# Attention and gated linear layer in one kernel: when ScalarE's Silu table is loaded, and new orders on all engines

## The chip, the cores and the metric

The kernel runs on the 8 cores of one Trainium2 chip; a die holds four of them. Each core has TensorE (PE, matrix products into PSUM), VectorE (DVE), ScalarE (ACT, activations, which read a table of functions), GpSimd (POOL) and a queue for transfers (SP). The metric is device time in microseconds of the slowest core. There is no traffic between the cores.

## The reference

```python
x = x + xattn(layernorm(x), ctx, mask)     # x, ctx: (4, 512, 512); no softmax:
#   scale = 448 / max|a|; q(a) = float8_e4m3(a * scale) / scale, for both operands
#   xattn = einsum('bmk,bkn->bmn', q(layernorm(x)), q(ctx)) + mask
x = x + ffn(layernorm(x))                  # over the 4 positions l, batch = 512
# ffn(x): x = silu(x_prev * w0 + x * w1)
#   q = silu(x @ Wq); k = x @ Wk; v = x @ Wv; g = x @ Wg     (16 heads)
#   q, k = rotary(q), rotary(k)
#   logits = v . router (2 ways); argmax gives one of two groups per head;
#   scores = softmax; q weighted by score / (count so far), k by the choice
#   o = tril(q k^T / sqrt(16)) v ; o normalised per head (mean, variance)
#   out = (silu(g) * o) @ Wout
```

The first part needs two maxima over the whole input (of the normalised x and of ctx) before anything can be quantised.

## The kernel before

Each core owns 64 of the 512 rows of each of the 4 positions: two tiles of 128 rows (positions 0 and 1, positions 2 and 3). Every core reads all of x and ctx to get the two maxima; that is the first 37 us. All orders are written by hand: each engine runs a list of calls at the end of its section, and semaphores tie them together.

**Rounding.** Tile 0 of x is rounded by GpSimd, tile 1 by VectorE (`round_up`, `round_down`). TensorE turns it (`turn_own`, through `ps_xq`), ScalarE copies it out of PSUM (`take_own`). The context is split in three parts of fp8 for each position l: z (ScalarE, `ctx_z_round`), a and c (VectorE, `ctx_a_round`, `ctx_c_round`). `attend((0, 1), "zac")` and `attend((2, 3), "zac")` multiply each part for two positions into `ps_x`, bank 0 or 1. Of z the kernel writes

```python
nc.scalar.activation(ctx_z[:, l, :], craw[:, l, :], ACT.Identity, scale=sc[:, 0:1],
                     saturate=True).then_inc(s_ctx_z, 1)
```

**Weights of v.** `centre_wv(u)`, eight units on TensorE, combine Wv with the centring of heads and the router; `take_wv(u)` evacuates them on ScalarE.

**Second normalisation.** `add_x1(t)` adds the attention to x and takes mean and variance (`bn_stats`, `bn_aggr`) on VectorE, GpSimd raises to the power -1/2 (`ln2`), `normalise(t)` writes xn, `turn_x1(t)` turns it (`xnT`, banks 4 and 5). `silu_first` makes y of position 0 from it on ScalarE; `tap_here`, `convolve` and `silu_y` make the others.

**Projections.** `project_qk(l)`, `project_v(l)`, `project_g(l)`, 16 passes each on TensorE; `take_qk`, `take_v`, `take_g` on ScalarE. `turn(l)` is the rotation on VectorE: two products and their sum. `choices`, `count_*` and `claims` on GpSimd find which heads go which way; `share_of`, `pick`, `weigh` on VectorE make the output o(l) of position l; `square_o`, `head_squares`, `head_powers` its variance per head (the last by root and reciprocal); `gate` and `norm` make z(l), `turn_z` and `take_zT` turn it. `project_rows` multiplies positions 0 and 1 with Wout, `project_halves(2)` and `(3)` the last two; `add_rows`, `add_halves` add x1, and SP stores.

Three activations of one column write results that nobody reads:

```python
nc.scalar.activation(table_warm[:, 0:1], mhalf[:, 0:1], ACT.Identity, scale=mhalf[:, 0:1], saturate=True)  # L214
nc.scalar.activation(silu_warm[:, :], mhalf[:, 0:1], ACT.Silu)                                              # L328
nc.scalar.activation(root_warm[:, :], half[:, :], ACT.Sqrt)                                                 # L355
```

`keep_warm` and `keep_on` are matmuls whose results nobody reads either.

Of the kernel before, what the change touches and what calls it, by code (L numbers as in the profile page):

```python
# [10 lines left out]
def xattn_ffn_kernel(nc: bass.Bass, x, ctx, mask, w_qk, w_v_turned, w_g, w_o, w_taps, w_routes, c_ident, c_centre,  # L11
# [5 lines left out]
    ACT = mybir.ActivationFunctionType  # L17
# [4 lines left out]
    K = D // P  # L22
# [21 lines left out]
    with ExitStack() as es:  # L44
        def sb(name, shape, dt=f32):
            return es.enter_context(nc.sbuf_tensor(name, shape, dt))

        def sem(name):
            return es.enter_context(nc.semaphore(name))
# [32 lines left out]
        xqT = sb("xqT", [P, 3, OWN, K * P], bf16)  # L82
        xm, x1 = sb("xm", [P, OWN, D]), sb("x1", [P, OWN, D])
        ln2 = sb("ln2", [P, OWN, 2])
        xn = sb("xn", [P, OWN, D])
        conv = sb("conv", [P, OWN, K, P])
        y = sb("y", [P, OWN, K, P])
# [27 lines left out]
        ps_x = bank[0], bank[1]  # L115
        ps_amax_x, ps_amax_c = bank[6], bank[7]
        ps_mask = bank[4], bank[5]
        ps_xq = bank[4], bank[5]
        ps_wv = bank[2], bank[3], bank[6], bank[7]
        ps_spare = bank[5]  # L120
        ps_t = bank[4], bank[5]
# [31 lines left out]
        s_maskB, s_mask, s_xm, s_AO = sem("s_maskB"), sem("s_mask"), sem("s_xm"), sem("s_AO")  # L153
        s_centred, s_W, s_wve = sem("s_centred"), sem("s_W"), sem("s_wve")
        s_x1, s_var2, s_rstd2, s_xn, s_xnT, s_tap, s_conv = (sem(f"s_{n}") for n in ("x1", "var2", "rstd2", "xn", "xnT", "tap", "conv"))
        s_y = [sem(f"s_y{l}") for l in range(L)]
        s_route, s_cnt, s_same, s_pick, s_weight, s_claim, s_x1h = (
            sem(f"s_{n}") for n in ("route", "cnt", "same", "pick", "weight", "claim", "x1h"))
# [43 lines left out]
        def _(act):  # L202
# [50 lines left out]
            def take_own(t):  # L253
                act.wait_ge(s_xqT, t + 1)
                nc.scalar.activation(xqT[:, 0, t, :], ps_xq[t][:, 0:K * P // 2].bitcast(bf16), ACT.Copy).then_inc(s_xqe, 1)

            def ctx_z_round(l):
                nc.scalar.activation(ctx_z[:, l, :], craw[:, l, :], ACT.Identity, scale=sc[:, 0:1],  # L258
                                     saturate=True).then_inc(s_ctx_z, 1)

            def take_wv(u):
                act.wait_ge(s_W, u + 1)
                nc.scalar.activation(Wv[:, u // 2, u % 2, :], ps_wv[u % 4][:, 0:2 * BLOCK], ACT.Copy).then_inc(s_wve, 1)  # L263
# [29 lines left out]
            def take_v(l):  # L293
# [5 lines left out]
                act.wait_ge(s_route, l + 1)  # L299
                nc.scalar.activation(th[:, l, :], route[:, l, :], ACT.Tanh, scale=0.5).then_inc(s_th, 1)  # L300

            def take_g(l):
                act.wait_ge(s_G, l + 1)
                nc.scalar.activation(sg[:, l, :], ps_g[l][:, 0:HALF], ACT.Silu).then_inc(s_ge, 1)

            def square_o(first, n):
                act.wait_ge(s_o, first + n)
                nc.scalar.activation(osq[:, first:first + n, :], o[:, first:first + n, :], ACT.Square).then_inc(s_osq, n)
# [5 lines left out]
            def take_zT(l):  # L314
                act.wait_ge(s_zT, l + 1)
                nc.scalar.activation(zT[:, l, :], ps_zT[l][:, 0:HALF], ACT.Copy).then_inc(s_zTe, 1)

            take_own(0)
            act.wait_ge(s_sc, 1)
            ctx_z_round(0)  # L320
            ctx_z_round(1)
            ctx_z_round(2)
            for u in range(4):
                take_wv(u)
            ctx_z_round(3)
            take_own(1)
            take_wv(4)
            nc.scalar.activation(silu_warm[:, :], mhalf[:, 0:1], ACT.Silu)  # L328
            silu_first()
            tap_here(0)  # L330
            take_wv(5)
            take_wv(6)
# [1 line left out]
            silu_y(1)  # L334
            take_qk(0)
            take_v(0)
            take_qk(1)
            tap_here(1)
            take_v(1)
# [1 line left out]
            silu_y(2, 2, 4)  # L341
            silu_y(3)
            take_g(0)
            take_qk(2)
            take_v(2)
            square_o(0, 2)
            take_qk(3)
            take_g(1)
            take_v(3)
            square_o(2, 1)  # L350
            take_g(2)
            take_zT(0)
# [9 lines left out]
        def _(dve):  # L362
# [117 lines left out]
            def add_x1(t):  # L480
# [6 lines left out]
                link(nc.vector.bn_aggr(mv[:, t, :], bst[:, t, :]))  # L487
                nc.vector.tensor_scalar(ln2[:, t, 0:1], mv[:, t, 1:2], LN_EPS, None, ALU.add).then_inc(s_var2, 1)  # L488

            def normalise(t):  # L490
                dve.wait_ge(s_rstd2, t + 1)
                nc.vector.tensor_scalar(xn[:, t, :], x1[:, t, :], mv[:, t, 0:1], ln2[:, t, 1:2],
                                        ALU.subtract, ALU.mult).then_inc(s_xn, 1)

# [12 lines left out]
                    if k == K - 1 or t and k % 2:  # L507
                        ins.then_inc(s_conv, 1)

            def turn(l):  # L510
                dve.wait_ge(s_turns, 16)
                dve.wait_ge(s_qe, l + 1)
                groups = raw[:, l, :].rearrange("p (g x j) -> p g x j", x=2, j=HDK // 2)
                cos = turns[:, l, 0, :].unsqueeze(1).broadcast_to([P, 16, HDK])
                sin = turns[:, l, 1, :].rearrange("p (x j) -> p x j", x=2).unsqueeze(1).broadcast_to([P, 16, 2, HDK // 2])
                nc.vector.tensor_tensor(tmp[:, 0, :].rearrange("p (g j) -> p g j", j=HDK),
                                        raw[:, l, :].rearrange("p (g j) -> p g j", j=HDK), cos, ALU.mult)
                link(nc.vector.tensor_tensor(tmp[:, 1, :].rearrange("p (g x j) -> p g x j", x=2, j=HDK // 2),
                                             groups[:, :, ::-1, :], sin, ALU.mult))
                link(nc.vector.tensor_tensor(turned[:, l, :], tmp[:, 0, :], tmp[:, 1, :], ALU.add))  # L520

            def dot(first, n):
# [97 lines left out]
            ctx_c_round(1)  # L620
            out_scale()
            round_up(1)
            round_down(1)
            add_x1(0)
            normalise(0)
            ctx_a_round(2)
            ctx_c_round(2)
# [1 line left out]
            scale_own(1)  # L629
            ctx_a_round(3)  # L630
            ctx_c_round(3)
            turn(0)
            add_x1(1)
            normalise(1)
            turn(1)
            convolve(1)
            dot(0, 2)
            share_of(0, 2)
# [1 line left out]
            pick(1)  # L640
            weigh(0)
            weigh(1)
            turn(2)
            dot(2, 1)
            share_of(2, 1)
            head_squares(0, 2)
            pick(2)
            weigh(2)
            dot(3, 1)
            gate(0, 2)  # L650
            norm(0, 2)
            share_of(3, 1)
            head_squares(2, 1)
            gate(2, 1)
            pick(3)
            weigh(3)
# [10 lines left out]
        def _(pool):  # L667
# [72 lines left out]

            for t in range(OWN):
                pool.wait_ge(s_var2, t + 1)
                nc.gpsimd.tensor_tensor(ln2[:, t, 1:2], ln2[:, t, 0:1], mhalf[:, 0:1], ALU.pow).then_inc(s_rstd2, 1)  # L743
            choices(0, 2)
            count_first_two()
# [7 lines left out]
                nc.gpsimd.tensor_tensor(hrstd[:, those, :], hvar[:, those, :],  # L753
                                        mhalf[:, 0:n * HEADS].rearrange("p (l h) -> p l h", l=n), ALU.pow).then_inc(s_hrstd, 1)

            head_powers(0, 2)
            choices(3, 1)
            count_fourth()
            claims(3)
            head_powers(2, 1)  # L760

        @block.tensor
        def _(pe):
# [17 lines left out]
            def keep_on(n):  # L781

                pe.wait_ge(s_x1, 1)
                for _ in range(n):
                    nc.tensor.matmul(ps_qk[0][:, 0:P], ident16[:, :], ident16[:, :], start=True, stop=True)

            def turn_own(t):
# [15 lines left out]
            def attend(ls, parts):  # L803

                t = ls[0] // 2
                for of in parts:
                    part_, ready, i = {"z": (ctx_z, s_ctx_z, 0), "a": (ctx_a, s_ctx_a, 1), "c": (ctx_c, s_ctx_c, 2)}[of]
                    pe.wait_ge(ready, ls[-1] + 1)
                    pe.wait_ge(s_xqe if of == "z" else s_xqs, t + 1)
                    for k in range(K):  # L810
                        for l in ls:
                            at = slice(k * P + l % 2 * TOK, k * P + (l % 2 + 1) * TOK)
                            ins = nc.tensor.matmul(ps_x[t][rows(l % 2), :], xqT[:, i, t, at], part_[:, l, k * D:(k + 1) * D],  # L813
                                                   start=of == "z" and k == 0, stop=of == "c" and k == K - 1)
                if "c" in parts and ls[-1] % 2:
                    ins.then_inc(s_AO, 1)
# [15 lines left out]

            def turn_x1(t):
                pe.wait_ge(s_xn, t + 1)
                if t == 0:
                    pe.wait_ge(s_xqe, 2)
# [83 lines left out]
            for u in range(4):  # L920
                centre_wv(u)
            attend((0, 1), "zac")
            turn_own(1)
            for u in range(4, 8):
                centre_wv(u)
            keep_on(6)
            turn_x1(0)
            keep_on(5)
            project_qk(0)
            project_v(0)  # L930
            attend((2, 3), "zac")
# [1 line left out]
            project_v(1)  # L933
            turn_x1(1)
            project_g(0)
            project_qk(2)
            project_v(2)
            project_qk(3)
            project_g(1)
            project_v(3)  # L940
            project_g(2)
            project_g(3, (0, 1, 2))
            turn_z(0)
# [1 line left out]
            project_g(3, (3,))  # L945
            project_rows()
            turn_z(2)
            turn_z(3)
            project_halves(2)
            project_halves(3)  # L950
# [62 lines left out]
```

## Time and profile before

| what | value |
|---|---|
| time, median of 3 runs | 91.23 us (91.22 to 91.25) |
| the profiled execution | 90.98 us, slowest span 88.9 us (core 2) |
| busy share of the span, core 2 | PE 63%, DVE 75%, ACT 51%, POOL 32% |
| chain that ended last | PE 25%, DVE 20%, DMA 15%, ACT 15%, POOL 13% |
| largest lines in it | loading X 15%, projections (L849) 14%, z rounds (L258) 9% |

A share of busy time says little here: the stages have different limits. The first 37 us wait for data and maxima, the next 12 for ScalarE and VectorE in turn, then TensorE runs without a break to 73 us, and the rest is a chain across all engines.

### The profile page before, as it was taken

The numbers are of one execution on the slowest core, as the hardware profiler recorded it, in microseconds if no ns is written. First come the engines' busy times: TensorE is split into PE (matmuls) and PEld (weight loads), VectorE is DVE, ScalarE is ACT, GpSimd is POOL, SyncE is SP. The second block draws the span as 40 slices with busy tenths as digits, with TensorE's granted clock in tenths as the row PEclk, the third lists the DMA queues.
The fourth block names the chain that finished last, engine by engine and source line by source line (L and its number), as shares of the span: only waits on it lengthen the run. The fifth ranks groups of instructions, "written<-read, shape, count | busy, mean of one in ns | idle before, by whom it ended". The sixth has DMA issues, their size and how long they took to land.

```text
span 88.9 us, 1363 instructions; the slowest of 8 cores (87.2 to 88.9 us)
## 1 busy us (share of the span) xinstructions
PE 56.1 (63%) x465; PEld 38.8 (44%) x465; DVE 66.6 (75%) x139; ACT 45.2 (51%) x110; POOL 28.4 (32%) x46
## 2 busy tenths in 40 slices
PE   0690000000000999694996899999999999947970
PEld 0210000000000999592485776766788764304530
DVE  1071983899999999699987997879898995974110
ACT  0609099676950066299999950229243326541000
POOL 0002944869200248700001000014134996930000
PEclk9999999999999999999999999999999999998598
DMA  2999999989999999899500000040000000001111
GB/s 33 326 162 294 307 313 332 227 230 402 424 332 241 312 355 286 283 383 354 236 26 0 0 7 0 20 98 0 0 7 0 0 0 0 0 0 62 64 59 59
DMA packets 3640, 13.85 MB, mean 156 GB/s; under 512 B 817, under 2 KB 1457, under 8 KB 2481
## 3 DMA queue, kind: packets, MB, share of 16 engines
q1 hardware_dynamic: 3344, 13.69, 48.0%
q10 hardware_dynamic: 290, 0.08, 0.5%
q8 instruction: 4, 0.07, 0.3%
q14 instruction: 2, 0.02, 0.0%
HBM read 12.98 MB, written 0.52 MB: 152 GB/s over the span
## 4 chain that ended last, share of the span: by engine, by line
PE 25%; DVE 20%; DMA 15%; ACT 15%; POOL 13%; issue 4%; POOLq 3%; SPq 1%; DVEq 0%
DMA X<-in_x 15%; PE bank L849 14%; ACT ctx_z L258 9%; DVE xmax L381 8%; PE bank L916 6%; POOL hrstd L753 4%; DVE cmax L387 4%; POOLq L44 3%; PE bank L813 3%; DVE hvar L584 2%; ACT Wv L263 2%; DVE bst L394 1%; POOL xq L694 1%; POOL val L693 1%; SPq L170 1%
## 5 line engine op out<-in xcount | busy, mean ns | idle before, releaser
L773 PE MATMUL bank<-ident,rmax 128*128 128x128 f32 x2 | 0.8, 486 | 22.1 <-DVE rmax L431 22.1
L235 ACT ACTIVATE squares<-X,nmean 128x512 f32<-128x512 f32 x16 | 11.1, 714 | 6.1 <-DVE nmean L399 6.0
L773 PEld LDWEIGHTS bank<-ident,rmax 128*128 128x128 f32 x2 | 0.5, 310 | 23.8 <-issue 23.8
L381 DVE TENSOR_REDUCE xmax<-squares 128x2 f32<-128x1024 f32 x8 | 9.5, 1207 | 0.3 <-ACT squares L235 0.3
L387 DVE TENSOR_REDUCE cmax<-craw 128x1 f32<-128x1024 f32 x8 | 9.3, 1208 | 0.0
L394 DVE BATCH_NORM_STATS2 bst<-X 128x6 f32<-128x512 f32 x6 | 3.9, 686 | 6.5 <-DMA X<-in_x 6.5
L849 PE MATMUL bank<-Wqk,y 128*64 128x256 f32 x64 | 7.7, 381 | 0.6 <-ACT y L271 0.6
L849 PE MATMUL bank<-Wv,y 128*64 128x264 f32 x64 | 7.9, 386 | 0.0
L779 PE MATMUL bank<-ident 128*128 128x128 bf16 x98 | 7.8, 257 | 0.0
L258 ACT ACTIVATE ctx_z<-craw,sc 128x2048 fp8e4<-128x2048 f32 x4 | 7.8, 1998 | 0.0
L849 PE MATMUL bank<-Wg,y 128*64 128x256 f32 x64 | 7.7, 382 | 0.0
L779 PEld LDWEIGHTS bank<-ident 128*128 128x128 bf16 x98 | 7.7, 120 | 0.1
L743 POOL TENSOR_TENSOR ln<-ln,mhalf 128x1 f32<-128x1 f32 x2 | 1.1, 548 | 19.8 <-DVE ln L488 19.8
L753 POOL TENSOR_TENSOR hrstd<-hvar,mhalf 128x16 f32<-128x16 f32 (+1 forms) x2 | 6.3, 3126 | 0.2
L849 PEld LDWEIGHTS bank<-Wqk,y 128*64 128x64 f32 x64 | 5.3, 137 | 2.2 <-issue 1.0
L685 POOL TENSOR_TENSOR tree<-X 128x512 f32<-128x512 f32 x4 | 5.1, 1270 | 3.7 <-DMA X<-in_x 3.7
L849 PEld LDWEIGHTS bank<-Wv,y 128*64 128x64 f32 x64 | 5.5, 137 | 1.5
L849 PEld LDWEIGHTS bank<-Wg,y 128*64 128x64 f32 x64 | 5.1, 137 | 1.7 <-issue 0.3
L767 PE MATMUL bank<-mask_row,ones 1*64 1x512 f32 x8 | 3.7, 1066 | 3.0 <-DMA mask_row<-in_mask 3.0
L916 PE MATMUL bank<-Wo,X 128*64 128x256 f32 x32 | 5.4, 510 | 0.0
L462 DVE TENSOR_SCALAR ctx_a<-craw,sc 128x2048 fp8e4<-128x2048 f32 x4 | 5.1, 1281 | 0.1
L678 POOL TENSOR_TENSOR xm<-xm,X 128x512 f32<-128x512 f32 x2 | 2.5, 1259 | 8.0 <-ACT xm L241 8.0
(129 smaller groups left out, 122.8 us busy)
## 6 DMA issues: line engine op xcount, KB each, us to landing
X<-in_x SPq DMA_DIRECT2D x3, 1024.0 KB, 13.7
craw<-in_ctx SPq DMA_DIRECT2D x4, 512.0 KB, 22.0
craw<-in_ctx SPq DMA_DIRECT2D x2, 1024.0 KB, 21.6
X<-in_x SPq DMA_DIRECT2D x2, 512.0 KB, 5.7
Wvt<-in_w_v_turned SPq DMA_DIRECT2D x1, 1024.0 KB, 26.3
Wqk<-in_w_qk SPq DMA_DIRECT2D x1, 1024.0 KB, 23.7
Wg<-in_w_g SPq DMA_DIRECT2D x1, 1024.0 KB, 24.9
Wo<-in_w_o SPq DMA_DIRECT2D x1, 1024.0 KB, 26.6
```

The lines of the kernel that those rows point to most:

```text
L235: ins = nc.scalar.activation(squares[:, n % 3, i % PARTS, :], X[:, i, :], ACT.Square, bias=nmean[:, i:i + 1], accum_out=None if c in MOMEN ...
L258: nc.scalar.activation(ctx_z[:, l, :], craw[:, l, :], ACT.Identity, scale=sc[:, 0:1], saturate=True).then_inc(s_ctx_z, 1)
L381: nc.vector.tensor_reduce(xmax[:, c * PARTS:(c + 1) * PARTS], squares[:, n % 3, :, :], AX, ALU.max).then_inc(s_xmax, 1)
L387: return nc.vector.tensor_reduce(cmax[:, h:h + 1], craw[:, h // 2, h % 2 * width:(h % 2 + 1) * width], AX, ALU.max, apply_absolute_value=True)
L394: ins = nc.vector.bn_stats(bst[:, i, :], X[:, c * PARTS + i, :])
L462: nc.vector.tensor_scalar(ctx_a[:, l, :], craw[:, l, :], sc[:, 0:1], 0.5, ALU.mult, ALU.mult, saturate=False).then_inc(s_ctx_a, 1)
L685: link(nc.gpsimd.tensor_tensor(here[:, :, :], X[:, at, 0:D // 2], X[:, at, D // 2:], ALU.add))
L753: nc.gpsimd.tensor_tensor(hrstd[:, those, :], hvar[:, those, :], mhalf[:, 0:n * HEADS].rearrange("p (l h) -> p l h", l=n), ALU.pow).then_i ...
L767: ins = nc.tensor.matmul(ps_mask[l // 2][rows(l % 2), :], ones[:, 0:TOK], mask_row[:, l, :], start=True, stop=True)
L779: nc.tensor.matmul(ps_spare[:, 0:P], ident16[:, :], ident16[:, :], start=True, stop=True)
L849: ins = nc.tensor.matmul(ps[rows(h), 0:width], y[:, l // 2, k, rows(l % 2)], w[:, k, h * width:(h + 1) * width], start=k == 0, stop=k == K ...
L916: ins = nc.tensor.matmul(ps_out[l][rows(c), 0:HALF], zT[:, l, j * P + h * TOK:j * P + (h + 1) * TOK], Wo[:, b, c * HALF:(c + 1) * HALF], s ...
```

## The change

- ScalarE: `silu_warm` stands first in the list, ahead of `take_own(0)`. The z round of position 1 is done in two halves, and `attend` waits for z by halves (`s_ctx_z` counts quarters now). `take_own(1)` stands behind `silu_first`; for that `turn_own(1)` goes to bank 1 and behind `turn_x1(0)`, in the place of five warming matmuls.
- Second tile's x1: the sum comes out of the addition itself, and ScalarE squares (`square_x1`) with the mean as bias; GpSimd adds epsilon.
- `turn(l)` is cut in `turn_products` and `turn_sum`; the sum of position 0 stands behind the addition of x1. `add_x1(0)` goes ahead of `round_down(1)`.
- TensorE projects v of positions 2 and 3 earlier; ScalarE, VectorE and GpSimd follow (`choices(3)` ahead of the powers of heads 0 and 1, `gate` of positions 0 and 1 apart). Three more warming matmuls stand before `turn_z(3)`.

```diff
-        ps_xq = bank[4], bank[5]
+        ps_xq = bank[4], bank[1]
-            def ctx_z_round(l):
-                nc.scalar.activation(ctx_z[:, l, :], craw[:, l, :], ACT.Identity, scale=sc[:, 0:1],
-                                     saturate=True).then_inc(s_ctx_z, 1)
+            def ctx_z_round(l, first=0, end=K):
+                at = slice(first * D, end * D)
+                nc.scalar.activation(ctx_z[:, l, at], craw[:, l, at], ACT.Identity, scale=sc[:, 0:1],
+                                     saturate=True).then_inc(s_ctx_z, end - first)
+            def square_x1():
+                act.wait_ge(s_shift, 1)
+                act.wait_ge(s_x1, 2)
+                nc.scalar.activation(xn[:, 1, :], x1[:, 1, :], ACT.Square, scale=D ** -0.5, bias=x1shift[:, 0:1],
+                                     accum_out=mv[:, 1, 1:2]).then_inc(s_var2, 1)
+            nc.scalar.activation(silu_warm[:, :], mhalf[:, 0:1], ACT.Silu)
             take_own(0)
             act.wait_ge(s_sc, 1)
             ctx_z_round(0)
-            ctx_z_round(1)
+            ctx_z_round(1, 0, 2)
+            ctx_z_round(1, 2, 4)
             ctx_z_round(2)
             for u in range(4):
                 take_wv(u)
             ctx_z_round(3)
+            take_wv(4)
+            silu_first()
             take_own(1)
-            take_wv(4)
-            nc.scalar.activation(silu_warm[:, :], mhalf[:, 0:1], ACT.Silu)
-            silu_first()
             tap_here(0)
...
             take_v(0)
+            square_x1()
             take_qk(1)
...
+            take_v(2)
             take_qk(2)
-            take_v(2)
             square_o(0, 2)
+            take_v(3)
             take_qk(3)
             take_g(1)
-            take_v(3)
             square_o(2, 1)
...
+            def add_x1_summed():
+                dve.wait_ge(s_AO, 2)
+                dve.wait_ge(s_xm, 2)
+                nc.vector.scalar_tensor_tensor(out=x1[:, 1, :], in0=ps_x[1][:, :], scalar=sc[:, 3:4], in1=xm[:, 1, :],
+                                               op0=ALU.mult, op1=ALU.add, accum_out=x1sum[:, :]).then_inc(s_x1, 1)
+                dve.wait_ge(s_x1, 2)
+                nc.vector.tensor_scalar(x1shift[:, 0:1], x1sum[:, :], -(D ** -1.5), None, ALU.mult).then_inc(s_shift, 1)
+                nc.vector.tensor_scalar(mv[:, 1, 0:1], x1sum[:, :], 1.0 / D, None, ALU.mult).then_inc(s_mean2, 1)
...
             round_up(1)
+            add_x1(0)
             round_down(1)
-            add_x1(0)
...
-            turn(0)
-            add_x1(1)
+            turn_products(0)
+            add_x1_summed()
+            turn_sum(0)
             normalise(1)
...
-            turn(2)
-            dot(2, 1)
+            gate(0, 1)
+            turn_products(2)
+            turn_sum(2)
             share_of(2, 1)
             head_squares(0, 2)
+            dot(2, 1)
             pick(2)
             weigh(2)
+            share_of(3, 1)
             dot(3, 1)
-            gate(0, 2)
+            head_squares(2, 1)
+            gate(1, 1)
             norm(0, 2)
-            share_of(3, 1)
-            head_squares(2, 1)
             gate(2, 1)
...
+                if t == 1:
+                    link(nc.gpsimd.tensor_scalar(ln2[:, 1, 0:1], mv[:, 1, 1:2], LN_EPS, None, ALU.add))
...
-            head_powers(0, 2)
             choices(3, 1)
             count_fourth()
+            head_powers(0, 2)
             claims(3)
...
+                        if of == "z" and k % 2 == 0:
+                            pe.wait_ge(ready, ls[-1] * K + k + 2)
...
             attend((0, 1), "zac")
-            turn_own(1)
             for u in range(4, 8):
                 centre_wv(u)
             keep_on(6)
             turn_x1(0)
-            keep_on(5)
+            turn_own(1)
...
             project_g(0)
+            project_v(2)
             project_qk(2)
-            project_v(2)
+            project_v(3)
             project_qk(3)
             project_g(1)
-            project_v(3)
             project_g(2)
...
             turn_z(2)
+            keep_on_late(3)
             turn_z(3)
```

## Rows read from the trace of the kernel before

**Rows 1.** Spans and mean granted clock of two cores.
```profile
core 2: 88.9 us, clock 0.977
core 3: 88.6 us, clock 0.998
```
**Rows 2.** Timeline of ScalarE, core 2: start us, us, engine, line, operation, count.
```profile
2.13 1.28 ACT L214 ACT_TABLE_LOAD   x1 [2.13 <-issue]
...
47.36 1.28 ACT L328 ACT_TABLE_LOAD   x1
...
75.22 1.28 ACT L355 ACT_TABLE_LOAD   x1
```
**Rows 3.** The same timeline, 37 to 49 us; in brackets idle time before it.
```profile
37.30 0.60 ACT L255 ACTIVATE xqT<-bank 128x512 bf16<-128x512 bf16 x1 [2.47 <-PE bank L792]
37.79 5.78 ACT L258 ACTIVATE ctx_z<-craw,sc 128x2048 fp8e4<-128x2048 f32 x3
...
46.92 0.42 ACT L263 ACTIVATE Wv<-bank 128x264 f32<-128x264 f32 x1
...
48.76 0.91 ACT L271 ACTIVATE y<-bank,taps 128x64 f32<-128x64 f32 x4
```
**Rows 4.** Timeline of PE, core 2, 38 to 60 us.
```profile
38.44 2.02 PE L829 MATMUL bank<-centre,Wvt 128*128 128x132 f32 x16
41.73 1.05 PE L813 MATMUL bank<-ctx_z,xqT 128*64 128x512 fp8e4 x8 [1.27 <-ACT ctx_z L258]
...
47.71 0.66 PE L838 MATMUL bank<-ident,xn 128*128 128x128 f32 x4 [0.42 <-DVE xn L492]
...
49.21 1.95 PE L849 MATMUL bank<-Wqk,y 128*64 128x256 f32 x16 [0.56 <-ACT y L271]
...
58.96 0.66 PE L838 MATMUL bank<-ident,xn 128*128 128x128 f32 x4
```
**Rows 5.** Timeline of VectorE, core 2: the two additions of x1.
```profile
43.95 0.69 DVE L445 SCALAR_TENSOR_TENSOR xq<-mag,val 128x512 bf16<-128x512 bf16 x1
44.56 0.74 DVE L483 SCALAR_TENSOR_TENSOR x<-bank,sc,xm 128x512 f32<-128x512 f32 x1
...
55.62 0.75 DVE L483 SCALAR_TENSOR_TENSOR x<-bank,sc,xm 128x512 f32<-128x512 f32 x1 [0.58 <-PE bank L813]
...
58.16 0.55 DVE L492 TENSOR_SCALAR xn<-x,mv,ln 128x512 f32<-128x512 f32 x1 [0.66 <-POOL ln L743]
```
**Rows 6.** Timeline of GpSimd, core 2: the power of tile 1.
```profile
57.58 0.54 POOL L743 TENSOR_TENSOR ln<-ln,mhalf 128x1 f32<-128x1 f32 x1 [10.51 <-DVE ln L488]
```
**Rows 7.** Line L235: ns min/median/max of the reads of sums.
```profile
L235 ACT ACTIVATION_READ_ACCUMULATOR squares<-X,nmean x10: 186/187/188, 14.6 to 25.4; 128x1 f32 x10
```
**Rows 8.** Timeline of PE, core 2, the tail.
```profile
73.54 0.65 PE L892 MATMUL bank<-ident,X 128*128 128x128 f32 x4 [0.20 <-DVE X L601]
...
74.77 3.65 PE L903 MATMUL bank<-Wo,X 128*64 128x512 f32 x16
79.04 0.44 PE L892 MATMUL bank<-ident,X 128*128 128x128 f32 x2 [0.62 <-DVE X L601]
80.47 0.44 PE L892 MATMUL bank<-ident,X 128*128 128x128 f32 x2 [0.99 <-DVE X L601]
80.84 5.36 PE L916 MATMUL bank<-Wo,X 128*64 128x256 f32 x32
```
**Rows 9.** Timeline of PE, core 3, its last group.
```profile
82.25 3.67 PE L916 MATMUL bank<-Wo,X 128*64 128x256 f32 x32
```
**Rows 10.** Timeline of GpSimd, core 2, the tail.
```profile
68.95 3.51 POOL L753 TENSOR_TENSOR hrstd<-hvar,mhalf 128x16 f32<-128x16 f32 x1
72.55 0.26 POOL L714 TENSOR_SCALAR wins<-craw 128x8 f32<-128x8 f32 x1
...
75.72 2.74 POOL L753 TENSOR_TENSOR hrstd<-hvar,mhalf 128x8 f32<-128x8 f32 x1
```
**Rows 11.** Timeline of VectorE, core 2: the products of `weigh(3)`.
```profile
75.70 1.22 DVE L568 TENSOR_TENSOR craw<-craw,coef 128x1024 f32<-128x1024 f32 x1
```

More of the change, by code:

```diff
@@ L84, in xattn_ffn_kernel @@
         ln2 = sb("ln2", [P, OWN, 2])
+        x1sum, x1shift = sb("x1sum", [P, 1]), sb("x1shift", [P, 2])
         xn = sb("xn", [P, OWN, D])
@@ L155, in xattn_ffn_kernel @@
         s_x1, s_var2, s_rstd2, s_xn, s_xnT, s_tap, s_conv = (sem(f"s_{n}") for n in ("x1", "var2", "rstd2", "xn", "xnT", "tap", "conv"))
+        s_shift, s_mean2, s_turn = sem("s_shift"), sem("s_mean2"), sem("s_turn")
         s_y = [sem(f"s_y{l}") for l in range(L)]
@@ L488, in add_x1 @@
                 nc.vector.tensor_scalar(ln2[:, t, 0:1], mv[:, t, 1:2], LN_EPS, None, ALU.add).then_inc(s_var2, 1)
+            def add_x1_summed():
[6 more added lines that the diff above has]
+                nc.vector.tensor_scalar(mv[:, 1, 0:1], x1sum[:, :], 1.0 / D, None, ALU.mult).then_inc(s_mean2, 1)
             def normalise(t):
                 dve.wait_ge(s_rstd2, t + 1)
+                if t == 1:
+                    dve.wait_ge(s_mean2, 1)
                 nc.vector.tensor_scalar(xn[:, t, :], x1[:, t, :], mv[:, t, 0:1], ln2[:, t, 1:2],
@@ L508, in convolve, with turn_products @@
                         ins.then_inc(s_conv, 1)
-            def turn(l):
+            def turn_products(l):
                 dve.wait_ge(s_turns, 16)
@@ L516, in turn, with turn_sum @@
                 nc.vector.tensor_tensor(tmp[:, 0, :].rearrange("p (g j) -> p g j", j=HDK),
-                                        raw[:, l, :].rearrange("p (g j) -> p g j", j=HDK), cos, ALU.mult)
-                link(nc.vector.tensor_tensor(tmp[:, 1, :].rearrange("p (g x j) -> p g x j", x=2, j=HDK // 2),
-                                             groups[:, :, ::-1, :], sin, ALU.mult))
+                                        raw[:, l, :].rearrange("p (g j) -> p g j", j=HDK), cos, ALU.mult).then_inc(s_turn, 1)
+                nc.vector.tensor_tensor(tmp[:, 1, :].rearrange("p (g x j) -> p g x j", x=2, j=HDK // 2),
+                                        groups[:, :, ::-1, :], sin, ALU.mult).then_inc(s_turn, 1)
+            def turn_sum(l):
+                dve.wait_ge(s_turn, 2 * l + 2)
                 link(nc.vector.tensor_tensor(turned[:, l, :], tmp[:, 0, :], tmp[:, 1, :], ALU.add))
@@ L631, in _ @@
             ctx_c_round(3)
-            turn(0)
-            add_x1(1)
+            turn_products(0)
+            add_x1_summed()
+            turn_sum(0)
             normalise(1)
-            turn(1)
+            turn_products(1)
+            turn_sum(1)
             convolve(1)
@@ L742, in _ @@
                 pool.wait_ge(s_var2, t + 1)
+                if t == 1:
+                    link(nc.gpsimd.tensor_scalar(ln2[:, 1, 0:1], mv[:, 1, 1:2], LN_EPS, None, ALU.add))
                 nc.gpsimd.tensor_tensor(ln2[:, t, 1:2], ln2[:, t, 0:1], mhalf[:, 0:1], ALU.pow).then_inc(s_rstd2, 1)
@@ L785, in keep_on, with keep_on_late @@
                     nc.tensor.matmul(ps_qk[0][:, 0:P], ident16[:, :], ident16[:, :], start=True, stop=True)
+            def keep_on_late(n):
+                pe.wait_ge(s_zTe, 1)
+                for _ in range(n):
+                    nc.tensor.matmul(ps_zT[0][:, 0:P], ident16[:, :], ident16[:, :], start=True, stop=True)
             def turn_own(t):
@@ L807, in attend @@
                     part_, ready, i = {"z": (ctx_z, s_ctx_z, 0), "a": (ctx_a, s_ctx_a, 1), "c": (ctx_c, s_ctx_c, 2)}[of]
-                    pe.wait_ge(ready, ls[-1] + 1)
+                    if of != "z":
+                        pe.wait_ge(ready, ls[-1] + 1)
                     pe.wait_ge(s_xqe if of == "z" else s_xqs, t + 1)
                     for k in range(K):
+                        if of == "z" and k % 2 == 0:
+                            pe.wait_ge(ready, ls[-1] * K + k + 2)
                         for l in ls:
@@ L834, in turn_x1 @@
                 pe.wait_ge(s_xn, t + 1)
-                if t == 0:
-                    pe.wait_ge(s_xqe, 2)
                 for k in range(K):
```

## The prediction

> **What bounds the kernel now.** I read the cores' spans first. Core 2 is the slowest, core 3's span is 0.3 us shorter [rows 1], for different reasons: from the middle on, core 3 runs the same sequence 1.42 us later (its last block of matmuls starts at 82.25 us, core 2's at 80.84), while core 2's block takes 5.36 us and core 3's 3.67 for the same 32 matmuls [rows 8, 9]. Core 2 did that block mostly at a granted clock of 0.5, which is 1.2 GHz; its PE had been idle 0.62 and 0.99 us in the 2.05 us before 80.47 [rows 8]. No other core's block was slow. So the time after is core 3's path, unless some core loses clock again. Times below are core 2's; add 1.42 for core 3.
>
> Then the chain of waits and the timelines of each engine. From 37.3 to 49.2 us ScalarE leads: it copies the first tile, rounds the context (z, four rounds; three take 5.78), evacuates Wv, loads a table and makes y [rows 2, 3]; PE starts the 24 blocks of projections at 49.21 [rows 4]. From there PE is nearly always busy to 73.3. The tail is a chain of VectorE and GpSimd with two slow powers (3.51 and 2.74 us) [rows 10], and PE ends it.
>
> **The table of ScalarE, the step that decides.** Before, three loads of 1.28 us: at the start, ahead of `silu_warm` and ahead of `root_warm` [rows 2]. Each of these activations is one column wide, nobody reads its result, and each is of a different kind: a saturated Identity into fp8 (L214), Silu, Sqrt. All four z rounds are saturated Identities and lie before Silu's load. After that load the kernel uses Copy, Abs, Square and Tanh without another, but never a saturated Identity. The change moves `silu_warm` ahead of `take_own(0)`, into an idle time of 2.47 us [rows 3]: that load and its activation (1.28 + 0.20) are hidden. But five z activations now come behind it and Silu again behind them. L214 warms exactly the saturated form though plain Identities and Squares come first, so I take it that this form has a table that Silu's does not hold. Then two loads come back where nothing hides them: one between `take_own(0)` and the first z round, one ahead of `silu_first`. Bounds: 0 and 2 x 1.28.
>
> The trace has the load itself at 1.28 us, and ScalarE going on 0.02 us later (47.36 + 1.28 = 48.64, next at 48.66). The Trainium skill, "ScalarE: Activation LUTs", section "What ACT_TABLE_LOAD costs", adds 1.38 us of draining for each switch, 2.66 together; by that the sum below would be up to 2.8 us higher. The row shows no such drain here, so 1.28 stands.
>
> **Front, step by step.** `take_own(0)` ends at 37.90; load to 39.2. A z round costs 1.89 from start to start; a half lies between a 512-wide activation (0.60 [rows 3]) and that, interpolated 1.05. So z0 39.2 to 41.1, first half of z1 to 42.2, second to 43.3. PE's first two k of z start at 42.3, the others at 43.35; then a and c, 0.86 each by the pitch of z, a, c before (41.73 to an end at 44.5), end at 45.7 against 44.5: +1.2. `add_x1(0)` now stands before `round_down(1)` (0.69), and VectorE would be free at 43.9 [rows 5], but it waits for PE: 45.75. `round_down(1)` falls into the 0.67 us in which VectorE waited for GpSimd's power: free. From the add to the transposes 3.15 us (44.56 to 47.71) [rows 4, 5]: 48.9. The second transpose reaches ScalarE 0.48 us later (as 80.47 to 80.95 in the tail): 49.4. If the second load stands behind that wait, it ends at 50.7, and the first projection, 0.45 us after y starts (48.76 to 49.21), comes at 51.1: **+1.9**. If it stands ahead of the wait, ScalarE reaches it at 48.4 (`take_wv(4)` ended at 47.34, +1.3 -0.47 for the moved `take_own(1)` +0.2 for the halves), y starts at 49.7 and the projections at 50.15: **+0.94**. The only load with a wait (2.13) had its wait long over, so the trace decides nothing. `silu_first` waits on two semaphores; I take the later.
>
> The bank swap lets `turn_own(1)` (0.25) go behind `turn_x1(0)` and the copy behind `silu_first`; the taps come 0.5 later, and the fourth c round ends at about 56.1, just as PE reaches it (51.1 + 5.2 = 56.3): no loss, but no slack.
>
> **The clock.** Before, PE's idle 1.27 us from 40.45 [rows 4] cost nothing on any core; 1.6 us idle in 2.05 halved the clock on one core of eight, and that cost 5.36 - 3.67 = 1.7 [rows 8, 9]. Now PE is idle 40.45 to 42.3 and 42.75 to 43.35, 2.4 of 2.9 us, more than either. I expect the lower level on most cores. It hits a and c (1.7 us at full clock, up to 1.7 more, estimate 1.1 as it comes at any point), and before the projections PE idles again 1.0 and 1.4 us with 0.75 of work between, where some cores lose up to 1.7. For the slowest of eight I take **+1.5**, bounds 0 and 3.4.
>
> **Second tile.** Before, add to xn takes 2.54 us (55.62 to 58.16) [rows 5]. New: add 0.75, reading out the sum (bounds 0.02 and 0.19, the latter ScalarE's read [rows 7]; I take 0.1, between them), shift 0.15, handing over 0.1, Square with its read 0.81, handing over 0.08, GpSimd's added addition 0.28, power 0.54 [rows 6], 0.04: 2.85, 0.3 later. VectorE saves 1.0 us of statistics, but in a wait. The sum of `turn(0)` falls into the wait too; before, it lay in 0.58 us of idle time ahead of the add, so it gains nothing. Transposes of tile 1 were bound by PE, 0.25 us after xn was ready (58.71 to 58.96): loss **0.1**. Behind the Square on ScalarE stand `take_qk(1)` (0.3 later, then `turn(1)`, hidden by xn), the taps and `take_v(1)`; SP's copies of x1 need its sum alone and are used 20 us later.
>
> **Tail.** The projections are the same in number; v of positions 2 and 3 now end 1.75 and 3.5 us earlier. Then `choices(3)` (72.55 before, 1.9 us with the counting) runs at 67.6, ahead of the 3.51 us power, which therefore starts at 69.9 instead of 68.95 and ends at 73.4 [rows 10]. `norm(0, 2)` follows at 73.7 instead of 72.8: `turn_z(0)` at 74.5 instead of 73.54, **+0.9** on PE [rows 8]. The split of `gate(0, 2)` into two costs VectorE 0.1, inside these times. On VectorE, `turn(2)` waits for the later qk: o(2) 0.55 later; but `share_of(3)` no longer waits 1.0, so `weigh(3)` starts at 74.9 instead of 75.70 [rows 11], the second power (from 74.15) ends before it is wanted, and the last norm is done at 79.35 instead of 80.45. PE by then: four transposes, the last block of g, `project_rows` 3.65 [rows 8] end at 79.35, `turn_z(2)`, three warming matmuls (0.2, covered by this same wait), `turn_z(3)` at 79.87, last projections at 80.24 instead of 80.84. **-0.6**, with the 0.1 of the second tile in it. PE has no idle time near the end, so core 2's 1.7 are not lost there again; core 3 never had them.
>
> **Sum.** Core 3: 88.6 + 1.9 - 0.6 + 1.5 = 91.4 us of span, +2.5 to the slowest before. The profiled execution took 90.98, so 93.5; it lay 0.25 under the median of 91.23.
>
> **Rivals.**
> - Two loads, but the second hidden by standing ahead of its wait, or a clock that holds. Both: 88.6 + 0.94 - 0.6 = 88.9, so 91.0. Load hidden and clock lost in attention only: xnT comes at 50.5, +1.75, 91.8. Load exposed and clock held: 88.6 + 1.9 - 0.6, 92.0. For it: nothing in the trace shows a load behind a wait.
> - No load comes back: the saturated Identity is served by Silu's table, so moving `silu_warm` only hides 1.48 us. Then half of z1 is ready at 40.8, c ends at 44.25, y starts with xnT at 47.9 and the projections at 48.35, -0.86. 88.6 - 0.86 - 0.6 = 87.1: 89.2 us, faster. It decides from fewer than one load on the path. A rule speaks for it: the Trainium skill, "ScalarE: Activation LUTs", section "Table sets: the hidden batching unit", says that cheap functions such as copy, identity and abs appear in every set; by it the result is this one, if saturating counts as identity. No row shows it, and L214's form speaks against.
> - The tail's reordering turns on itself: if `norm(0, 2)` came 0.6 later still, PE would gain nothing; +0.6 on any of the above.
>
> **Chances.** Forecast (two loads, the second exposed, clock lost) 0.5, alone 92.6 to 94.6; two loads with a milder course 0.38 (91.0 to 92.1); no load back 0.08; others 0.04. Range 91.0 to 94.6: it leaves out the no-load case and the far end of the clock's cost. A change of 0.2%, 91.05 to 91.41, is about what a measurement can tell; only the mildest course ends there. Faster 0.09, same 0.05, slower 0.86.
>
> **What would show it.** Five table loads on ScalarE instead of three, one before the first z and one before y; c of the first attention ending near 45.7 or later; the first projection near 51.1 plus the clock's share; a granted clock of 0.5 on several cores between 43 and 57 us and none at the end; `norm(0, 2)` waiting for hrstd; no idle PE between `project_rows` and the end. Three loads and a first projection at 48.3 would make me wrong from the first step.

## The result and the profile after

The changed kernel takes **94.85 us** (median of 4 runs, 93.91 to 95.77), the kernel before 91.22 (91.07 to 91.25): ratio **1.040** (95% interval 1.034 to 1.046), slower. The direction is the one forecast; the time lies 1.35 us above the forecast of 93.5 and 0.25 us above the range. The profiled execution took 94.55 us with a slowest span of 92.1. Ratios, and the medians of the experiments below, leave out executions in the slower of the chip's two states (those more than 1.5% above the fastest of the same kernel, or with one die over 1% longer at a lower clock), which lowers four medians, those of `no_warm`, `fill_first`, `late_old_tail` and `late_round_first`, by 0.1 to 0.3 us.

The spans of its eight cores, with the mean granted clock, say most of it:

```profile
core 0: 92.0 us, clock 0.963
core 1: 90.9 us, clock 0.981
core 2: 91.0 us, clock 0.981
core 3: 89.7 us, clock 0.981
core 4: 91.0 us, clock 0.981
core 5: 88.9 us, clock 1.000
core 6: 92.1 us, clock 0.963
core 7: 90.3 us, clock 0.981
```

The mean comes in steps of 0.019: seven of eight cores met the lower level once or twice, one never. By the lengths of their groups on PE, cores 0, 3, 4, 6 and 7 met it in the first attention, cores 0, 1, 2 and 6 in the first projections. In each of the four executions at least one core met both (mean 0.963). Before, core 2 met it once, at the end [rows 1, 8]. The core that never met it (core 5) is as long as the slowest of before.

ScalarE on core 6 (start us, us, operation, idle time before it):

```profile
34.89 1.28 ACT L328 ACT_TABLE_LOAD   x1
36.19 0.20 ACT L328 ACTIVATE silu_warm<-mhalf 128x1 f32<-128x1 f32 x1
37.35 0.60 ACT L257 ACTIVATE xqT<-bank 128x512 bf16<-128x512 bf16 x1 [0.96 <-PE bank L831]
37.97 1.28 ACT L261 ACT_TABLE_LOAD   x1
39.26 5.97 ACT L261 ACTIVATE ctx_z<-craw,sc 128x2048 fp8e4<-128x2048 f32 x4
...
51.38 1.28 ACT L274 ACT_TABLE_LOAD   x1 [2.87 <-PE bank L878]
52.67 0.93 ACT L274 ACTIVATE y<-bank,taps 128x64 f32<-128x64 f32 x4
...
81.75 1.28 ACT L367 ACT_TABLE_LOAD   x1
```

With the one at the start that is five loads instead of three [rows 2]. The load for Silu at 34.89 is hidden, as meant. But at L261, the z rounds, the table has to come back, and at L274 (`silu_first`) Silu's again. The row of the load at 51.38 names what it waited for: the engine was idle 2.87 us until the first of PE's transposes (L878) were done, and only then did the load begin. It stands behind the wait, although loading a table needs nothing that the wait guards.

PE on the same core:

```profile
38.49 2.02 PE L871 MATMUL bank<-centre,Wvt 128*128 128x132 f32 x16
42.45 0.62 PE L855 MATMUL bank<-ctx_z,xqT 128*64 128x512 fp8e4 x4 [1.94 <-ACT ctx_z L261]
43.40 1.07 PE L855 MATMUL bank<-ctx_z,xqT 128*64 128x512 fp8e4 x4 [0.32 <-ACT ctx_z L261]
44.25 1.92 PE L855 MATMUL bank<-ctx_a,xqT 128*64 128x512 fp8e4 x8
45.96 1.32 PE L855 MATMUL bank<-ctx_c,xqT 128*64 128x512 fp8e4 x8
...
50.86 0.66 PE L878 MATMUL bank<-ident,xn 128*128 128x128 f32 x4 [1.25 <-DVE xn L516]
...
53.13 3.49 PE L889 MATMUL bank<-Wqk,y 128*64 128x256 f32 x16 [1.39 <-ACT y L274]
56.34 2.21 PE L889 MATMUL bank<-Wv,y 128*64 128x264 f32 x16
...
80.06 0.65 PE L932 MATMUL bank<-ident,X 128*128 128x128 f32 x4 [1.03 <-DVE X L628]
...
81.29 3.65 PE L943 MATMUL bank<-Wo,X 128*64 128x512 f32 x16
84.88 0.44 PE L932 MATMUL bank<-ident,X 128*128 128x128 f32 x2
...
85.32 0.39 PE L932 MATMUL bank<-ident,X 128*128 128x128 f32 x2
85.79 3.67 PE L956 MATMUL bank<-Wo,X 128*64 128x256 f32 x32
```

Against [rows 4]: PE is idle 1.94 us ahead of z instead of 1.27. Then from the second half of z to early in c each group takes about twice its time. The same again in the first projections. Core 5, in the same execution, shows the times at full clock, 1.03 instead of 1.92 and 1.95 instead of 3.49:

```profile
42.52 0.62 PE L855 MATMUL bank<-ctx_z,xqT 128*64 128x512 fp8e4 x4 [1.94 <-ACT ctx_z L261]
...
43.92 1.03 PE L855 MATMUL bank<-ctx_a,xqT 128*64 128x512 fp8e4 x8
...
51.66 1.95 PE L889 MATMUL bank<-Wqk,y 128*64 128x256 f32 x16 [1.39 <-ACT y L274]
```

Core 6's clock by stretches of 1 us (us, PE busy and instructions, granted clock, share and GB/s of the transfers) puts both stretches at 0.5, which is 1.2 GHz:

```profile
43.00:44.00 1.00, 0.68 (x6) 0.57 0.35 131
44.00:45.00 1.00, 1.00 (x8) 0.50 0.23 98
45.00:46.00 1.00, 1.00 (x8) 0.50 0.18 74
46.00:47.00 1.00, 1.00 (x10) 0.73 0.10 41
...
53.00:54.00 1.00, 0.87 (x6) 0.69 0.00 0
54.00:55.00 1.00, 1.00 (x7) 0.50 0.00 0
55.00:56.00 1.00, 1.00 (x8) 0.50 0.00 0
56.00:57.00 1.00, 1.00 (x8) 0.61 0.00 0
```

Ahead of each stretch PE had waited: 1.94 and 0.32 us, and 1.25 and 1.39 us. Core 5 waited as long (1.94, 0.33, 1.24 and 1.39) and kept its clock. At the end nothing waits any more (84.88 to 85.79 without a break, against [rows 8]), and the last block runs at 3.67 us on every core.

### The profile page after: what moved, and what is told of

It reads as the page before. It is cut to its first block, busy times and chain, and to the rows that moved or that the text cites. A ratio compares the mean times of both kernels' runs of the same rounds, so it can differ in the third digit from the quotient of the medians.

```text
span 92.1 us, 1370 instructions; the slowest of 8 cores (88.9 to 92.1 us)
## 1 busy us (share of the span) xinstructions
PE 57.2 (62%) x463; PEld 39.1 (42%) x463; DVE 66.6 (72%) x140; ACT 49.1 (53%) x115; POOL 28.4 (31%) x47
## 4 chain that ended last, share of the span: by engine, by line
PE 34%; DVE 19%; DMA 18%; ACT 10%; POOL 10%; issue 3%; SPq 2%; DVEq 0%; POOLq 0%; ACTq 0%
DMA X<-in_x 18%; PE bank L889 16%; PE bank L855 7%; ACT ctx_z L261 4%; PE bank L956 4%; PE bank L943 4%; DVE xmax L393 4%; POOL tree L716 3%; DVE cmax L399 2%; SPq L172 2%; POOL tree L717 2%; ACT L274 1%; ACT L261 1%; POOL val L724 1%; POOL xq L725 1%
## 5 line engine op out<-in xcount | busy, mean ns | idle before, releaser
L889 PE MATMUL bank<-Wqk,y 128*64 128x256 f32 x64 | 9.3, 437 | 1.4 <-ACT y L274 1.4
L261 ACT ACTIVATE ctx_z<-craw,sc 128x2048 fp8e4<-128x2048 f32 (+1 forms) x5 | 8.0, 1652 | 0.0
L889 PEld LDWEIGHTS bank<-Wqk,y 128*64 128x64 f32 x64 | 6.2, 154 | 3.3 <-issue 1.5
L479 DVE TENSOR_SCALAR ctx_c<-ctx_a 128x2048 fp8e4<-128x2048 fp8e4 x4 | 4.9, 1227 | 0.1
L250 ACT ACTIVATE val<-X,nb,rs 128x512 f32<-128x512 f32 x2 | 1.6, 807 | 6.3 <-POOL nb L731 6.3
```

Source lines behind the costliest of these rows:

```text
L261: nc.scalar.activation(ctx_z[:, l, at], craw[:, l, at], ACT.Identity, scale=sc[:, 0:1], saturate=True).then_inc(s_ctx_z, end - first)
L479: nc.vector.tensor_scalar(ctx_c[:, l, :], ctx_a[:, l, :], HW_MAX / 2, -HW_MAX / 2, ALU.min, ALU.max, saturate=False).then_inc(s_ctx_c, 1)
L889: ins = nc.tensor.matmul(ps[rows(h), 0:width], y[:, l // 2, k, rows(l % 2)], w[:, k, h * width:(h + 1) * width], start=k == 0, stop=k == K ...
```

## The experiments

All are set against the kernel before on the same chip, whose medians there were 90.8 to 91.2 us.

**1. The changed kernel with `silu_warm` in its old place.** `late_warm`:

```diff
-            nc.scalar.activation(silu_warm[:, :], mhalf[:, 0:1], ACT.Silu)
             take_own(0)
...
             take_wv(4)
+            nc.scalar.activation(silu_warm[:, :], mhalf[:, 0:1], ACT.Silu)
             silu_first()
```

> The changed kernel with silu_warm back behind take_wv(4), where Silu comes next; all else of the change kept. Theory (the two table loads that came back, the second behind a wait, and the clock lost in the idle time they make, are the whole loss): three loads in the trace, the first projection near 48.9 us of a core like core 2 of before (49.2), the lower clock neither there nor at the end; 89.2 to 90.0 us, faster than before by about 1.5%. Rival (the new orders or the sum of the second tile cost the time): stays above 93.

Measured: **88.73 us** (88.31 to 88.97), ratio 0.983 (0.972 to 0.995); one execution of the kernel before at 89.32 weighs on that ratio, and against the median of all its executions there, 90.98, it would be 0.975. One line is worth 6.1 us. The trace has three loads. In the profiled execution the clock is 0.999 or 1.0 on every core. The slowest core's PE:

```profile
41.56 0.62 PE L855 MATMUL bank<-ctx_z,xqT 128*64 128x512 fp8e4 x4 [0.51 <-ACT ctx_z L261]
...
48.43 0.66 PE L878 MATMUL bank<-ident,xn 128*128 128x128 f32 x4 [1.24 <-DVE xn L516]
...
49.50 1.95 PE L889 MATMUL bank<-Wqk,y 128*64 128x256 f32 x16 [0.19 <-ACT y L274]
```

Its copy of the first tile starts at 37.89, 0.59 later than in [rows 3]; so the first projection is at 48.91 in core 2's time before. The rest of the change does gain.

**2. One line alone.** `before_early`: the kernel before with only `silu_warm` moved ahead of `take_own(0)`.

> The kernel before with one line moved: silu_warm ahead of take_own(0), as the change has it. Theory (this one line is the loss): five loads, z starts 1.3 us later, the first attention ends near 45.9, y waits for a load behind xnT, first projection near 51.2 plus the clock's share, PE idle 2.6 us at a stretch ahead of the first z, most cores at 1.2 GHz in attention; 93.8 to 95.5 us, 3 to 4.5% slower than before. Rival (loads cost what they do only because the new orders leave no slack): 92 to 93.

Measured: **96.21 us** (94.99 to 96.3), ratio 1.057 (1.048 to 1.065): moving this one line costs the kernel before 5.4 us against its median of 90.79. The time is above the 93.8 to 95.5 us that I had expected. So the line is the whole loss, and the rest of the change gives some back. The profile's slowest core met the lower clock three times (mean 0.943), after PE had been idle 2.70 us ahead of z, 1.34 ahead of the first projection and, in the old tail, 0.61 and 0.99:

```profile
43.16 1.92 PE L813 MATMUL bank<-ctx_z,xqT 128*64 128x512 fp8e4 x8 [2.70 <-ACT ctx_z L258]
...
52.76 3.60 PE L849 MATMUL bank<-Wqk,y 128*64 128x256 f32 x16 [1.34 <-ACT y L271]
...
86.05 5.36 PE L916 MATMUL bank<-Wo,X 128*64 128x256 f32 x32
```

**3. The load and its wait.** `two_warms` keeps the early `silu_warm` and has a second one behind `take_wv(4)`, ahead of `silu_first` and so of its wait. `no_warm` has none: one load less, but ahead of `silu_first`'s own activation.

```diff
 # two_warms
             take_wv(4)
+            nc.scalar.activation(silu_warm[:, :], mhalf[:, 0:1], ACT.Silu)
             silu_first()
 # no_warm
-            nc.scalar.activation(silu_warm[:, :], mhalf[:, 0:1], ACT.Silu)
             take_own(0)
```

> The changed kernel with silu_warm in both places: the first load back stays in front of z, the second now stands ahead of the wait for xnT. Theory (the second load costs its full 1.3 us because it starts only when the wait is over, and makes the second idle time of PE): y starts as soon as xnT is there, the first projection 1.3 us earlier on cores with full clock, the lower clock rarely met in the projections; 92.3 to 93.3 us. Rival (a load runs as early as the engine is free, so that an activation ahead of it changes nothing): 94.8, as the changed kernel.

> The changed kernel without silu_warm: no load ahead of z, one load ahead of y, behind the wait for xnT. Theory: z starts at 37.8, the first attention ends near 44.3, xnT near 48.3, load, first projection near 50.0 of a core like core 2, with 1.35 us of idle PE ahead of it, so that some cores lose clock; 91.3 to 92.8 us. Against late_warm this prices the wait in front of a load at 1.1 us plus clock. Rival (as for two_warms, loads don't wait): same as late_warm.

Measured: `two_warms` **91.29** (90.64 to 91.98), 3.6 us under the changed kernel and lower than I had put it; `no_warm` **92.05** (91.54 to 92.31), 3.3 above `late_warm`. ScalarE in `two_warms`:

```profile
47.98 1.28 ACT L339 ACT_TABLE_LOAD   x1
50.86 0.93 ACT L274 ACTIVATE y<-bank,taps 128x64 f32<-128x64 f32 x4 [1.38 <-PE bank L879]
```

and in `no_warm`:

```profile
48.19 1.28 ACT L274 ACT_TABLE_LOAD   x1 [1.31 <-PE bank L877]
49.49 0.93 ACT L274 ACTIVATE y<-bank,taps 128x64 f32<-128x64 f32 x4
```

with, on the same core's PE:

```profile
49.95 3.68 PE L888 MATMUL bank<-Wqk,y 128*64 128x256 f32 x16 [1.39 <-ACT y L274]
```

An unread activation ahead of the wait takes the load into time in which the engine waits anyway. Without it the load stands between the transposes and y: PE is idle 1.39 us ahead of the first projection, where `late_warm` has 0.19. One core of the profiled execution (92.94 us, the slowest of the four) then ran qk and v of position 0 in 3.68 and 3.27 us, both at 1.2 GHz, without any load ahead of z.

**4. The clock apart from the loads.** `after_filled`, `fill_first` and `fill_second` are the changed kernel with matmuls that nobody reads in PE's idle times.

```diff
+            keep_warm(30)                  # after_filled, fill_first
             attend((0, 1), "zac")
...
-            keep_on(6)
+            keep_on(24)                    # after_filled, fill_second
             turn_x1(0)
             turn_own(1)
+            keep_on(22)                    # after_filled, fill_second
             project_qk(0)
```

> The changed kernel with matmuls that nobody reads in the idle times of PE: 30 ahead of the first attention, 24 instead of 6 ahead of the first transposes, 22 ahead of the first projection. All five table loads stay. Theory (two stretches at 1.2 GHz, about 1.6 and 1.7 us, on top of the loads): granted clock 1.0 throughout, 91.8 to 92.6 us. Rival (the loads alone are the loss and the clock only shows it): 94.8.

> The changed kernel with 30 unread matmuls in the first idle time of PE only, ahead of the first attention. Theory (each of the two idle stretches costs the slowest core a stretch of 1.2 GHz by itself): attention at 2.4 GHz on all cores, the projections of position 0 still at 1.2 GHz on some; 92.8 to 93.8 us. Rival (the second loss of clock follows only from the first, through the longer wait): 91.2, as with all idle times filled.

> The changed kernel with unread matmuls only around the first transposes (24 instead of 6 ahead of them, 22 ahead of the first projection). Theory: attention at 1.2 GHz on most cores, projections at 2.4 GHz; the slowest core loses about 1.5 us; 92.3 to 93.2 us. Rival (the first loss is hidden, since ScalarE's rounds of z and its copies of Wv are as late): 91.2.

Measured, in this order: **91.20** (90.95 to 91.57, lower than expected), **92.75** (92.19 to 93.35) and **92.49** (92.25 to 93.05). All five loads are in each. With everything filled the eight spans of the profiled execution lie between 88.3 and 89.0 us, clock 0.997 to 1.000, and PE starts each stage where it did on a core with full clock:

```profile
42.56 0.62 PE L855 MATMUL bank<-ctx_z,xqT 128*64 128x512 fp8e4 x4 [0.26 <-ACT ctx_z L261]
...
51.71 1.95 PE L889 MATMUL bank<-Wqk,y 128*64 128x256 f32 x16 [0.17 <-ACT y L274]
```

So of 94.85 - 88.73 = 6.1 us, 94.85 - 91.20 = **3.65 are clock and 2.5 the two loads** (2 x 1.28 = 2.56). Each stretch costs by itself: with only the first filled, 1.55 remain above 91.2 (its slowest core ran the first projections in 3.63 us); with only the second filled, 1.3 (a in 1.92).

**5. The other parts, in `late_warm`.** `late_no_sum` takes back the second tile's sum, Square and GpSimd's addition; `late_old_tail` the orders behind `project_g(0)` on all engines and `keep_on_late`; `late_round_first` puts `round_down(1)` ahead of `add_x1(0)`; `late_whole_z` does z of position 1 in one piece.

```diff
 # late_no_sum
-            add_x1_summed()
+            add_x1(1)
-            square_x1()
 # late_old_tail, its TensorE part
+            project_qk(2)
             project_v(2)
-            project_qk(2)
-            project_v(3)
             project_qk(3)
             project_g(1)
+            project_v(3)
-            keep_on_late(3)
 # late_round_first
+            round_down(1)
             add_x1(0)
-            round_down(1)
 # late_whole_z
-            ctx_z_round(1, 0, 2)
-            ctx_z_round(1, 2, 4)
+            ctx_z_round(1)
```

> late_warm with the second tile's statistics on VectorE as before (no sum out of the addition, no Square on ScalarE, no addition on GpSimd). Theory (the new chain is 0.3 us longer, or no shorter, but TensorE is what the transposes of tile 1 wait for): xn 0.2 to 0.4 us earlier, transposes at the same time, same time as late_warm within 0.2 us, 88.6 to 88.9. Rival (the new chain is shorter and gains): 0.5 us slower than late_warm.

> late_warm with the orders behind the first g as in the kernel before, on all engines, and without the three matmuls ahead of turn_z(3). Theory: from first projection to the end 0.7 us longer on cores at full clock (35.3 instead of 34.6), and again two idle times of PE (0.6 and 1.0 us) near the end, where one core or another loses 1.7 us of clock; full-clock spans 0.7 above late_warm, time 89.4 to 91. Rival (the orders of the tail gain nothing, all of the gain of late_warm is in front): 88.7.

> late_warm with round_down(1) ahead of add_x1(0), as before. In the changed kernel round_down(1) runs on VectorE while GpSimd takes the power of tile 0, and that power takes 0.93 us, not 0.55. Theory (the two disturb each other, and the overlap gives back what the earlier addition gains): power 0.55 again, the addition 0.26 us later, xn 0.1 us earlier or the same; 88.5 to 88.8 us. Rival (the power's length is chance): power 0.9 either way, xn 0.26 later.

> late_warm with the z round of position 1 in one piece. Theory: the first attention ends 0.25 us later, y is bound by the table load as much as by xnT, so the first projection comes 0.1 to 0.25 us later; 88.7 to 89.0 us, not to be told from late_warm by the time. Rival (the halves are where late_warm's gain comes from): 89.5 or more.

| kernel | us | ratio to before (95%) | from PE's first projection to its last block |
|---|---|---|---|
| late_warm | 88.73 | 0.983 (0.972 to 0.995) | 49.50 to 80.48: 30.98 |
| late_no_sum | 88.59 | 0.975 (0.970 to 0.980) | 49.57 to 80.49: 30.92 |
| late_old_tail | 90.09 | 0.990 (0.984 to 0.996) | 48.50 to 80.22: 31.72 |
| late_round_first | 88.98 | 0.979 (0.973 to 0.985) | 49.22 to 80.20: 30.98 |
| late_whole_z | 89.32 | 0.984 (0.980 to 0.988) | 49.35 to 80.34: 30.99 |

The tail's new orders gain 0.74 us of path, and 1.4 of time, since with the old ones the last block still meets the lower clock (5.36 us on three of eight cores in its profile). The sum out of the addition gains nothing: from the start of the addition to xn 2.87 us with it (55.86 to 58.73), 2.72 without (55.93 to 58.65), and PE, busy until then, starts the transposes 9.83 us after the first projection with it and 9.75 without. Its pieces, in `late_round_first`, where VectorE's read of the sum is a row of its own:

```profile
55.57 0.75 DVE L506 SCALAR_TENSOR_TENSOR x<-bank,sc,xm 128x512 f32<-128x512 f32 x1 [0.49 <-PE bank L855]
56.25 0.08 DVE L506 DVE_READ_ACCUMULATOR x<-bank,sc,xm 128x1 f32 x1
...
58.45 0.55 DVE L516 TENSOR_SCALAR xn<-x,mv,ln 128x512 f32<-128x512 f32 x1 [1.53 <-POOL ln L776]
```

`late_round_first` answers its question. GpSimd's power of tile 0 in `late_warm`, with `round_down(1)` on VectorE beside it:

```profile
46.86 0.93 POOL L776 TENSOR_TENSOR ln<-ln,mhalf 128x1 f32<-128x1 f32 x1 [9.00 <-DVE ln L500]
```

and in `late_round_first`, without it:

```profile
46.84 0.55 POOL L776 TENSOR_TENSOR ln<-ln,mhalf 128x1 f32<-128x1 f32 x1 [9.26 <-DVE ln L500]
```

The power is 0.93 on all eight cores of the one and 0.55 or 0.56 on all of the other, so its length is not chance. The idle time that `round_down(1)` was to fill was not free: the power grew by 0.38. Relative to the first z on PE, the transposes begin 0.12 us earlier with the old order (6.75 instead of 6.87), although the addition starts 0.26 later. The first projection is at 7.94 in both, held by the table load; the difference of 88.73 and 88.98 in time is not explained by it and is within the scatter of the runs. The halves of z bring the first attention's end 0.3 us forward and the first projection 0.25. The time without them, 89.32, is 0.6 above `late_warm` and above the range expected for it; the ranges of the two overlap, and what more than the 0.25 there is in it stays open.

**6. What they point to.** `best`: `late_warm` with the statistics of tile 1 on VectorE as before, `round_down(1)` ahead of `add_x1(0)`, and `take_wv(4)` behind `silu_first` so that the load starts earlier.

```diff
 # its new part
-            take_wv(4)
             nc.scalar.activation(silu_warm[:, :], mhalf[:, 0:1], ACT.Silu)
             silu_first()
+            take_wv(4)
```

> late_warm with the statistics of tile 1 on VectorE as before, round_down(1) ahead of add_x1(0), and take_wv(4) behind silu_first, so that the table load starts 0.3 us earlier. Theory: power of tile 0 at 0.55, load over before xnT comes, first projection 0.2 us earlier than in late_warm; 88.3 to 88.7 us, 2.5% faster than the kernel before. Rival (VectorE's longer list makes a later stage wait): 89 or more.

Measured: **88.80** (88.58 to 89.53), ratio 0.978 (0.974 to 0.981): 1.9 to 2.6% faster than before, but not faster than `late_warm` and a little above what I had expected. The first projection is 0.2 us earlier (7.75 after the first z), but `attend((2, 3))` gives it back: its c group starts 1.15 us behind a instead of 0.87, as VectorE's last c round is not ready.

```profile
53.46 1.06 PE L850 MATMUL bank<-ctx_a,xqT 128*64 128x512 fp8e4 x8
54.61 1.05 PE L850 MATMUL bank<-ctx_c,xqT 128*64 128x512 fp8e4 x8
```

## Why the prediction was wrong in its size

**The table: right.** Five loads, at the two places named. The Trainium skill, "ScalarE: Activation LUTs", section "Table sets: the hidden batching unit", counts identity among the functions of every set; if saturating counted as identity, three loads would have stood here and the kernel would have come out near 89.2. The trace has five, and the measurement decides for the saturated Identity into fp8. Copy did run behind Silu's load without another (37.35, L257); a plain Identity behind it stands in no run, so that saturation is what makes the difference is argued, not shown. The same section says that the compiler puts a load before every activation that needs one, and the trace agrees: the two loads stand directly before the activations of L261 and L274. That the one at L274 also stands behind the wait is what its row shows. Each load took 1.28 us, with the next activation 0.01 to 0.02 us behind it and so without any draining: filled against `late_warm`, 2.5 us for two.

**The second load behind its wait: right.** This was chosen between two bounds without a row that decided it, so luck has a part in it; `two_warms` and `no_warm` show it.

**Front, 1.9 us on a core with full clock: 0.4 short.** Core 5 of the changed kernel, which never lost clock, starts its first projection 9.14 us after its first z (42.52 to 51.66); in core 2's time before (its copy of the first tile starts at 37.42, 0.12 later than in [rows 3]) that is 51.54, 2.3 later than 49.21. Up to the addition the steps came as forecast (45.74 instead of 45.75 in that time); from there to the transposes it took 3.53 us instead of 3.15. The missing 0.4 is the step in which `round_down(1)` "falls into the 0.67 us in which VectorE waited for GpSimd's power: free". The idle time was there, but the work put into it made the power 0.38 longer.

**The clock, "+1.5, bounds 0 and 3.4": the step that failed.** The mechanism and its places were right, the size was not. Against core 5, core 6 lost 1.5 in attention (first z to first projection 10.68 us instead of 9.14) and 1.7 in the projections of position 0 (53.13 to 58.35 instead of 51.66 to 55.19), together 3.2 against a term of 1.5, close to the upper bound; filling shows 3.65 of the time. The two losses had been weighed as if the slowest of eight cores met little more than one of them. In each of the four executions some core met both, and the slowest sets the time: the term had to be near the maximum.

**The base: wrong the other way.** I built on core 3 of before, 1.42 us late. That lag does not stay with the core; in the execution after, core 3's copy starts first of all (36.64), and the slowest core's at 37.35, as in [rows 3] (37.30). For core 6 the sum is 88.9 - 1.7 (the clock that core 2 lost before) + 2.3 + 3.2 - 0.7 = 92.0, measured 92.1. The forecast span of 91.4 had a lag of 1.4 too much and 0.4 + 1.7 too little, so that errors of opposite sign hid most of the clock's; without the lag the forecast would have been lower still. Of the miss of 1.35 us in time, 0.7 is in the span. Another 0.37 lies outside the spans (2.45 us between span and time, 2.08 before), and 0.3 is the median above the profiled execution; neither is explained.

**Second tile: right** (2.85 forecast, 2.87 measured; loss 0.1 forecast, 0.08 measured). **Tail: right** in size and place: from the first projection to the last block 32.66 us on core 6, 1.7 of it clock, so 30.96, and 30.97 on core 5, against 31.63 before [rows 4, 8]; -0.7 with a forecast of -0.6. `norm(0, 2)` waits as expected: PE idle 1.03 ahead of the transposes of z, none after.

## What to carry to other kernels

A one-element activation that warms a table pays only where no function outside that table comes between it and its use; count the loads in the whole list of the engine, per variant of a function (here a saturating Identity into fp8 needed a load where a Copy did not). Put it ahead of the wait of the first activation that needs it, as the load here started only when the wait was over. And price an idle time of TensorE on several cores by the worst of them: where waits of 1 to 2 us came back here, the clock cost more (3.65 us) than the loads (2.5).

## What the runs showed of the hardware that was not expected

- A table load of 1.28 us in front of TensorE cost 3.05 us of time on average (6.1 for two), 1.8 of it through the granted clock (3.65 for two).
- GpSimd's power on a 128x1 tile took 0.93 us with a 0.68 us two-input operation of VectorE beside it, 0.55 alone, and 0.66 for tile 1 in `late_no_sum` with the 0.42 us sum of the rotation beside it (without it, before, 0.54).
- VectorE's read of its sum is a row of 0.08 us; ScalarE's is 0.19 [rows 7].
- On one core of `no_warm`, in one execution, the lower clock lasted through both neighbouring blocks: 3.68 and 3.27 us instead of 1.95 and 1.98.
